# The decoder's attention over the encoder output, with scores computed twice in plain fp32 from 32-row groups of heads

**Profile.** The page is one execution under the profiler, slowest core; times in us unless marked ns, Lnnn a source line. Parts: engine busy times, 40 slices in busy tenths (PEclk is TensorE's granted clock), DMA queues, the critical chain, the costliest instruction groups (busy, mean ns, idle before and its releaser), DMA issues. The chain is left out here.

```text
span 5179.7 us, 194750 instructions
## 1 busy us (share of the span) xinstructions
PE 4545.6 (88%) x72650; PEld 2608.3 (50%) x72650; DVE 3820.0 (74%) x8367; ACT 3149.7 (61%) x5798; POOL 1301.1 (25%) x2275
## 2 busy tenths in 40 slices
PE   2648999999999999999999999998778664999968
PEld 0224555555555555555555555554333352666646
DVE  5538888888888898888888988996233353777732
ACT  0325787877777777777777877876344212444422
POOL 0553332332332332323323323320221110000000
PEclk9668999999999999999999999999899867999978
DMA  4341111111111111111111111110332103000012
GB/s 97 114 117 48 41 45 45 44 47 44 39 47 48 41 47 42 45 49 41 42 47 42 47 47 39 45 42 17 103 98 85 49 4 91 25 23 15 13 28 71
DMA packets 198674, 260.94 MB, mean 50 GB/s; under 512 B 116647, under 2 KB 155927, under 8 KB 197752
## 3 DMA queue, kind: packets, MB, share of 16 engines
q0 software_dynamic: 91136, 145.97, 11.0%
q1 hardware_dynamic: 106744, 103.53, 7.3%
HBM read 187.53 MB, written 61.49 MB: 48 GB/s over the span
## 5 line engine op out<-in xcount | busy, mean ns | idle before, releaser
L624 DVE CUSTOM_DVE_ANT_0 a_ps<-a_ps,strip 121x722 f32<-121x722 f32 (+1 forms) x3072 | 2744.9, 932 | 355.1 <-PE a_ps L675 240.8
L764 ACT ACTIVATE probs<-b_ps 121x482 f32<-121x482 f32 (+3 forms) x4608 | 2472.8, 571 | 692.9 <-PE b_ps L693 393.3
L690 PE MATMUL b_ps<-queries,keys 111*32 111x482 bf16 (+3 forms) x18432 | 1802.9, 368 | 44.7 <-PE o_ps L704 39.6
L675 PE MATMUL a_ps<-keys,queries 108*32 108x361 bf16 (+1 forms) x24576 | 1542.8, 322 | 57.2 <-DMA v_in<-d_v 30.8
L704 PE MATMUL o_ps<-probs,values 121*32 121x361 f32 x12288 | 1226.1, 467 | 0.4 <-ACT probs L764 0.4
L675 PEld LDWEIGHTS a_ps<-keys,queries 108*32 108x32 bf16 (+1 forms) x24576 | 577.1, 96 | 638.1 <-DVE tops L624 367.1
L690 PEld LDWEIGHTS b_ps<-queries,keys 111*32 111x32 bf16 (+1 forms) x18432 | 553.8, 96 | 511.4 <-ACT probs L764 275.2
L693 PE MATMUL b_ps<-band,ident 96*32 96x284 bf16 (+43 forms) x8704 | 655.2, 247 | 3.3 <-issue 3.0
L507 POOL DMA_DIRECT2D queries<-d_qp x384 | 223.7, 583 | 1246.0 <-PEq L734 1204.9
L704 PEld LDWEIGHTS o_ps<-probs,values 121*32 121x32 f32 x12288 | 381.3, 111 | 165.8 <-ACT probs L764 1.0
L624 DVE DVE_READ_ACCUMULATOR2_ANT tops<- 121x1 f32 (+1 forms) x3072 | 432.7, 141 | 1.5 <-issue 1.5
(11 more groups left out here) (238 smaller groups left out, 3375.7 us busy)
## 6 DMA issues: line engine op xcount, KB each, us to landing
band<-d_band POOLq DMA_DIRECT2D x128, 213.0 KB, 3.0
queries<-d_qp POOLq DMA_DIRECT2D x384, 67.7 KB, 2.6
keys<-d_kp POOLq DMA_DIRECT2D x384, 67.7 KB, 2.8
strip<-in_line POOLq DMA_DIRECT2D x48, 328.0 KB, 3.9
keys<-d_step POOLq DMA_DIRECT2D x128, 101.5 KB, 3.2
x_bias<-in_cross_line SPq DMA_DIRECT2D x4, 2256.2 KB
d_att<-result SPq DMA_DIRECT2D x512, 11.3 KB
d_shift<-turned SPq DMA_DIRECT2D x384, 2.2 KB
```

The lines of the kernel that those rows point to most:

```text
L624: nc.vector.tensor_tensor_reduce(out=block_ps, in0=block_ps, in1=strip[i][0:rows, x0:x0 + HALF].rearrange("p (c x) -> p c x", c=2), scale= ...
L675: last = nc.tensor.matmul(a_ps[p:p + w, 2 * half + c, 0:KC], queries[j][0:A_ROWS, KT * t + p:KT * t + p + w], keys[j][0:A_ROWS, HALF * hal ...
L690: last = nc.tensor.matmul(b_ps[p:p + w, c, 0:QL[c]], keys[j][0:ROWS, KT * t + p:KT * t + p + w], queries[j][0:ROWS, QS[c]:QS[c] + QL[c]], ...
L764: nc.scalar.activation(probs[0:rows, t % 2, QS[c]:QS[c] + QL[c]], b_ps[0:rows, c, 0:QL[c]], ACT.Exp).then_inc(exp_out, 1)
```

**Starting point.**

| | before |
|---|---|
| median of three runs | 5171.63 us |
| the profiled execution, its own time | 5181.35 us |
| its span in the profile | 5179.7 us |
| PE busy | 4545.6 us (88%) |
| DVE busy | 3820.0 us (74%) |
| ACT busy | 3149.7 us (61%) |
| POOL busy | 1301.1 us (25%) |
| mean granted clock of TensorE | 0.941 |

**Reference program.**

```python
def _rel_bias(emb, qlen, klen):              # klen = 1444, qlen = 100, MD = 128
    rp = jnp.arange(klen)[None, :] - jnp.arange(qlen)[:, None]
    bucket = jnp.where(rp < 0, jnp.minimum(-rp, MD - 1), jnp.minimum(rp, MD - 1) + MD)
    return emb[bucket].transpose(2, 0, 1)
...
memory = x                                   # encoder output, (8, 1444, 128)
y = y + _mha(yn, yn, dec_sa_in_w, dec_sa_in_b, dec_sa_out_w, dec_sa_out_b, sb)
y = y + _mha(_ln(y, dec_n2_s, dec_n2_b), memory, dec_ca_in_w, dec_ca_in_b, dec_ca_out_w, dec_ca_out_b, cb)
...
# in _mha: 16 heads of 8 channels
scores = jnp.einsum('bhqd,bhkd->bhqk', q, k) / jnp.sqrt(jnp.asarray(hd, xq.dtype))
attn = jax.nn.softmax(scores + bias[None], axis=-1)
out = jnp.einsum('bhqk,bhkd->bhqd', attn, v)
```

**Change tried.** The cross attention is written anew, and unrolled over its eight batches. Four heads share one masked copy of the queries: group g of four heads lies in array rows 32g to 32g+31, and each group has its own PSUM bank. Scores are computed twice. The first pass (`maximum`, queries by keys, 100 x 482 or 481) gives only row maxima, taken by VectorE from three rotating banks, 14 tiles ahead of the second. The second pass (`scores`, keys by queries) has keys on the partitions from the start, 121 x 400 for each group; the shift by the maximum is added by a further fp32r product of 8 rows, and the bias, nonzero only in the first two tiles once its far value is taken off, by products with the identity in two fp32r pieces. ScalarE exponentiates straight out of PSUM, 800 elements at a time. The value products take two heads at a time in four column strips, and a column of ones beside the values gives the sums of the softmax; for that the values are stored with 17 columns for two heads in place of 16. The bias table has 482 columns in place of 1,444.

```diff
-        vc, vl = (sb(f"c_{n}", [KT, NC, 4, D], fp32) for n in ("vc", "vl"))
+        vc, vl = sb("c_vc", [KT, NC, 4, H // 2, PAIR], fp32), sb("c_vl", [KT, NC, 4, D], fp32)
...
+                    dst = (lambda rows, t, many: v[0:rows, c, t:t + many, :, 0:2 * HD]) if v is vc else (
+                        lambda rows, t, many: v[0:rows, c, t:t + many, :].rearrange("p t (g x) -> p t g x", g=H // 2))
+                    for rows, t, many in [(KT, 0, full)] + ([(w - KT * full, full, 1)] if w % KT else []):
+                        last = nc.scalar.activation(dst(rows, t, many), v_ps[0:rows, D * t:D * (t + many)].rearrange("p (t g x) -> p t g x", t=many, g=H // 2), ACT.Copy)
...
-            nc.vector.memset(vc[:, NC - 1, 3, :], 0.0).then_inc(v_zero, 1)
+            nc.vector.memset(vc[:, :, :, :, :], 1.0).then_inc(v_zero, 1)
...
+XSLOTS = 3
+PAIR = 2 * HD + 1
+GROUPS = 4
+GHEADS = H // GROUPS
+X0, XC = 482, 481
+TURNS = 2 * KT + Q - 1
+AHEAD = NT + 2
+LAG = 3
+BANKS = 3
...
+        keys = [sb(f"keys{j}", [128, T]) for j in range(XSLOTS)]
+        qs = [sb(f"qs{j}", [128, GHEADS, Q]) for j in range(XSLOTS)]
+        vals = [sb(f"vals{j}", [KT, NT, H // 2 * PAIR]) for j in range(2)]
+        probs = [sb(f"probs{j}", [KT, GROUPS, GHEADS * Q]) for j in range(2)]
+        bias = sb("bias", [Q, H, X0])
+        bias_t = sb("bias_t", [KT, 2, H, Q])
+        bias_h, bias_l = sb("bias_h", [KT, 2, H, Q]), sb("bias_l", [KT, 2, H, Q])
+        tops = [sb(f"tops{i}", [Q, H, 3]) for i in range(2)]
+        shift = [sb(f"shift{i}", [128, GHEADS, Q]) for i in range(2)]
+        kept = [sb(f"kept{i}", [128, 4 * Q]) for i in range(2)]
+        s_ps = ctx.enter_context(nc.psum_tensor("x_s_ps", [128, GROUPS, 512], fp32))
+        m_ps = ctx.enter_context(nc.psum_tensor("x_m_ps", [128, BANKS, 512], fp32))
...
+            sp.dma_start(edge[:, :], m.inputs["cross_edge"].to_broadcast([128, H])).then_inc(const_in, 16)
+            sp.dma_start(masks[:, :, :], m.inputs["cross_masks"].rearrange("p (k h) -> p k h", k=2)).then_inc(const_in, 16)
+            load(0)
+            for k in range(GHEADS):
+                src = bass.AP(m.inputs["cross_line"].tensor, k * Q * (X0 + Q) + Q - 1, [[X0 + Q - 1, Q], [GHEADS * Q * (X0 + Q), GROUPS], [1, X0]])
+                sp.dma_start(bias[:, k:H:GHEADS, :], src).then_inc(bias_in[k], 16)
+            load(1)
+            for t in range(2):
+                src = bass.AP(m.inputs["cross_turn"].tensor, (1 - t) * KT + KT - 1, [[TURNS - 1, KT], [KT * TURNS, H], [1, Q]])
+                sp.dma_start(bias_t[:, t, :, :], src).then_inc(turn_in, 16)
+            load_values(0)
+            sp.dma_start(sel[:, :, :, :], m.inputs["cross_sel"].rearrange("p (k e c) -> p k e c", k=2, e=4)).then_inc(sel_in, 16)
+            load_values(1)
+            load(2)
+            for b in range(XSLOTS, B):
+                load(b)
+                load_values(b - 1)
+            load_values(B - 1)
+            sp.wait_ge(sel_in, 16)
...
+            def mask_queries(b):
+                if b >= XSLOTS:
+                    pool.wait_ge(scored, NT * (b - XSLOTS + 1))
+                nc.gpsimd.tensor_tensor(qs[b % XSLOTS][:, :, :], m.cq[:, b, :].unsqueeze(1).to_broadcast([128, GHEADS, Q]),
+                                        masks[:, 0, :].unsqueeze(2).to_broadcast([128, GHEADS, Q]), ALU.mult).then_inc(masked, 1)
+            pool.wait_ge(const_in, 32)
+            mask_queries(0)
+            for k in range(1, GHEADS):
+                pool.wait_ge(bias_in[k], 16)
+                for g in range(GROUPS):
+                    h = GHEADS * g + k
+                    nc.gpsimd.tensor_tensor(bias[:, h, :], bias[:, h, :], edge[0:Q, h:h + 1].to_broadcast([Q, X0]), ALU.subtract).then_inc(biased, 1)
+                if k == 1:
+                    mask_queries(1)
+            pool.wait_ge(turn_in, 32)
+            for t in range(2):
+                nc.gpsimd.tensor_tensor(bias_t[:, t, :, :], bias_t[:, t, :, :], edge[0:KT, :].unsqueeze(2).to_broadcast([KT, H, Q]), ALU.subtract).then_inc(turn_low, 1)
+            for t in range(2):
+                pool.wait_ge(turn_high, t + 1)
+                nc.gpsimd.tensor_tensor(bias_l[:, t, :, :].bitcast(fp32r), bias_t[:, t, :, :], bias_h[:, t, :, :], ALU.subtract).then_inc(turn_ready, 1)
...
+            def next_bank(n):
+                if n >= BANKS:
+                    pe.wait_ge(emptied, n - BANKS + 1)
+                return n % BANKS
+            def maximum(v, t, groups):
+                k, c = t // 3, t % 3
+                if t == 0:
+                    pe.wait_ge(loaded[v % XSLOTS], 16 * (v // XSLOTS + 1))
+                    pe.wait_ge(masked, v + 1)
+                lo, w = (0, X0) if c == 0 else (X0 + XC * (c - 1), XC)
+                for g in groups:
+                    bank = next_bank(place(v, t, g))
+                    nc.tensor.matmul(m_ps[0:Q, bank, 0:w], qs[v % XSLOTS][32 * g:32 * g + 32, k, :], keys[v % XSLOTS][32 * g:32 * g + 32, lo:lo + w], start=True, stop=True).then_inc(full, 1)
+            def turn(v):
+                bank = next_bank(place_turn(v))
+                pe.wait_ge(split_step, 2 * v + 2)
+                nc.tensor.transpose(m_ps[:, bank, 0:Q], pieces[:, :], m.ident[0:Q, 0:Q]).then_inc(full, 1)
+            def add_up(b):
+                bank = next_bank(place_sums(b))
+                pe.wait_ge(copied, b + 1)
+                for k in range(2):
+                    for e in range(4):
+                        last = nc.tensor.matmul(m_ps[:, bank, Q * k:Q * k + Q], sel[:, k, e, :], kept[b % 2][:, Q * e:Q * e + Q], start=(e == 0), stop=(e == 3), skip_group_check=True)
+                last.then_inc(full, 1)
+            def specials(v):
+                if v and v <= B:
+                    turn(v - 1)
+                if v >= LAG:
+                    add_up(v - LAG)
+            def scores(b, t):
+                j, n, rows = b % XSLOTS, NT * b + t, rows_of(t)
+                if t == 0:
+                    pe.wait_ge(shifted, b + 1)
+                if n:
+                    pe.wait_ge(exp_out, 2 * n)
+                if t < 2:
+                    if b == 0:
+                        pe.wait_ge(turn_ready, t + 1)
+                    for piece in (bias_h, bias_l):
+                        for g in range(GROUPS):
+                            nc.tensor.matmul(s_ps[0:rows, g, 0:GHEADS * Q], unit[0:KT, 0:rows].bitcast(fp32r),
+                                             piece[:, t, GHEADS * g:GHEADS * g + GHEADS, :].rearrange("p h x -> p (h x)").bitcast(fp32r),
+                                             start=piece is bias_h, stop=False, skip_group_check=True)
+                for g in range(GROUPS):
+                    nc.tensor.matmul(s_ps[0:rows, g, 0:GHEADS * Q], keys[j][32 * g:32 * g + 32, KT * t:KT * t + rows],
+                                     qs[j][32 * g:32 * g + 32, :, :].rearrange("p h x -> p (h x)"), start=t >= 2, stop=False, skip_group_check=True)
+                for g in range(GROUPS):
+                    last = nc.tensor.matmul(s_ps[0:rows, g, 0:GHEADS * Q], ones[32 * g:32 * g + 8, 0:rows].bitcast(fp32r),
+                                            shift[b % 2][32 * g:32 * g + 8, :, :].rearrange("p h x -> p (h x)").bitcast(fp32r), start=False, stop=True, skip_group_check=True)
+                last.then_inc(scored, 1)
+            def multiply(b, t):
+                n, rows = NT * b + t, rows_of(t)
+                pe.wait_ge(exp_out, 2 * n + 2)
+                if t == 0:
+                    pe.wait_ge(v_loaded[b % 2], 16 * (b // 2 + 1))
+                    if b:
+                        pe.wait_ge(copied, b)
+                for r in range(2):
+                    for i in range(4):
+                        p = 4 * r + i
+                        last = nc.tensor.matmul(o_ps[32 * i:32 * i + PAIR, 2 * Q * r:2 * Q * r + 2 * Q], vals[b % 2][0:rows, t, PAIR * p:PAIR * p + PAIR],
+                                                probs[n % 2][0:rows, p // 2, 2 * Q * (p % 2):2 * Q * (p % 2) + 2 * Q], start=(t == 0 and r == 0), stop=(t == NT - 1), skip_group_check=True)
+                last.then_inc(multiplied, 1)
+            pe.wait_ge(sel_in, 16)
+            pe.wait_ge(filled, 3)
+            for n in range(AHEAD):
+                maximum(n // NT, n % NT, range(GROUPS))
+                if n == NT:
+                    specials(1)
+            for n in range(B * NT):
+                ahead = n + AHEAD
+                v, t = ahead // NT, ahead % NT
+                scores(n // NT, n % NT)
+                if v < B:
+                    maximum(v, t, range(2))
+                if n:
+                    multiply((n - 1) // NT, (n - 1) % NT)
+                if v < B:
+                    maximum(v, t, range(2, GROUPS))
+                if t == 0:
+                    specials(v)
+            multiply(B - 1, NT - 1)
+            add_up(B - 1)
...
+            for n in range(B * NT):
+                rows = rows_of(n % NT)
```

(129 more changed lines are left out.)

123 lines of the change are left out of this document (42 added, 81 removed).

**Predicted.** TensorE was taken as the limit: 82 tiles x 4.0 = 328 us, plus 34, 40, 28 and 55, gives a 485 us stage in place of 690, 205 us less. Predicted 4966 us, between 4860 and 5080, chance of faster 0.88.

**After the run.** Run time went down by 3.5%.

The changed kernel takes 4988.88 us (median of four runs, 4979.8 to 4990.65) against 5170.56 us for the kernel before, measured beside it: a ratio of 0.9647, with a 95% interval of 0.963 to 0.9663, or 181.7 us less. The time lies in the range given, 22.9 us above the point.

What follows compares the result with a forecast made beforehand.

Steps and rivals of the forecast that it cites:

- Row strips overlap like column strips: Score products: those in separate row strips overlap; four exponent scores take 0.9 us, a pair of maximum scores 0.9 us.
- the case without overlap: Cross attention: row strips don't overlap; a tile takes 8.1 us, the stage about 900, the kernel 5380; chance of slower 0.10.
- TensorE stays the limit: Tile of 121 keys: TensorE takes 4.0 us with waits, VectorE under 3 us, ScalarE about 1.9 us.
- The 14 tiles of maxima ahead: Start of the stage: the first 14 tiles of maxima, run ahead, take 40 us.
- The last 14 tiles without new maxima: End of the stage: 14 tiles at 2.4 us each take 34 us.
- The bias tiles, turns and sums: Cross attention: these take 28 us over eight batches.
- Loads at the start: Start of the stage: 55 us for loads, with a third of the bias rows but the selectors queued last.

**Why the prediction was right, and which of its terms were off.**

**The cause.** The kernel got 181.7 us faster (5170.56 to 4988.88 us) because score products of 32 rows each, in different row strips, overlap on TensorE. With the new stage left as it is, but the queries masked over all 128 rows so that the score products of neither pass overlap, the kernel took 5301.62 us, 131 us slower than before the change. A tile of 121 keys took 7.45 us there and 3.58 us with strips, both at the full clock. Its stage was 313.7 us longer: 295 us from the first bias product to the last maximum, 26 us in the last 14 tiles, and 6 us less in the 14 tiles ahead. One exponent score instruction (keys by queries, the scores that ScalarE exponentiates) lasts 494 ns (median) with 32 rows and 499 ns with 128, so the strips shorten no product; they let four run at once. Dropping the turns, the copies and the chain of waits for each head pays for only part of computing every score twice; the strips pay for the rest and bring the gain.

**Row strips overlap like column strips: right.** The prediction took this from column strips in the encoder, where a product costs 0.20 us, against 0.67 us for a full product of this stage. Four exponent scores were forecast at 0.9 us and took 0.95 us, against 2.85 us with full rows: a factor of 3.0. The Trainium skill, in "TensorE: Matmul & The Clock Gate", section "Measured speedup vs the span model", gives 3.07 for four strips of 32 rows, with 512 columns; this trace agrees, with 400 columns. Two maximum products were forecast at 0.9 us and took 0.97 us, against 1.86 us: a factor of 1.9 from two strips. The forecast for the case without overlap was 8.1 us a tile, a stage of 900 us and a kernel of 5380 us; that case ran at 7.45 us, 822 us and 5301.62 us. The prediction's own terms for that stage add up to 82 x 8.1 + 14 x 4.6 + 14 x 3.6 + 28 + 55, some 861 us, not 900.

**TensorE stays the limit: right, with a part of VectorE in it.** A tile was forecast at 4.0 us and took 3.58 us. The forecast added the kinds of products up one after the other. In the trace a pair of maximum products and the first scores of the next tile start 0.01 us apart, which shortens the tile; no run prices that alone. With VectorE's reads cut to 64 columns a tile took 3.15 us, so 0.43 us of it is TensorE waiting for one of three banks; with half of the exponentials left out it stayed at 3.58 us, so the closed loop through the single set of score banks does not set it. This step was mis-sized by 82 x 0.42 = 34 us to the high side.

**Three terms were too low.** The stage was forecast at 485 us and took 508.6 us.

- The 14 tiles of maxima ahead were put at 40 us and took 54 us (4308.0 to 4362.0). TensorE ran them at the granted clock 0.50, a state that the sum had not in it. VectorE has a part too: with its reads cut to 64 columns they took 46.2 us at the same clock. What they take with strips at the full clock no run shows.
- The last 14 tiles without new maxima were put at 34 us and took 52 us. There nothing covers the exponentials: with half of them left out this part took 39 us, at a clock of 1.00. The clock fell to 0.61 between 4722 and 4748; where it stayed at 0.96 on the mean the part took 49 us, so it cost some 3 us.
- The bias tiles, turns and sums were put at 28 us for eight batches, 3.5 us each. A batch in the middle takes 51.6 us (value products at 4505.65 and, two batches on, at 4608.82), which is 12 x 3.58 = 43.0 and 8.6 us more. The bias products of two tiles alone take 3.3 us, the sums 2.0 us, and TensorE waits 1.5 us a batch (10.3 us in seven) until ScalarE has copied the result out, a wait that the sum had not in it.

The first two are short by 14 and 18 us, the third by about 36 us over seven changes of batch.

**Loads at the start: the reason right, the size a little high.** The prediction put 55 us there and said that the selectors stand last in the queue. TensorE waited 47.69 us, for just that load. With it issued first the wait was 8.73 us and the kernel took 4950.68 us, 38.2 us less: nearly all of the wait lay on the path. The wait before the change was 73.64 us, so 26 of the 182 us came from a shorter wait. The four loads of the bias table fell from 2256 to 753 KB each, which is the likely reason; no run changed that alone.

So the point was close, 4966 us against 4988.88, partly by luck, as errors of opposite sign cancelled: tiles and loads too dear by 34 and 7 us, the parts around them too cheap by 68.

**What to carry to other kernels.**

Products of 32 rows lasted as long here as products of 128 rows. Placed in four different row strips, and issued next to each other into banks of their own, four of them took a third of the time; neighbourhood and banks were not varied. Count that factor before restructuring: without it this stage, with twice the scores and no transposes, was slower than what it replaced. And look at what the first product of a stage waits for: a load that is needed only batches later was worth 38 us by its place in the queue.

**What the runs showed of the hardware that was not expected.**

With the score and shift products of all groups put in rows 0 to 31 TensorE was busy without a gap, and yet its clock stayed at 0.50 to 0.52, the level of 1.2 GHz, from 4310 to 5600 us; the kernel took 6016.52 us and a tile 14.80 us. With the same order of products over 128 rows the clock was 1.00 and a tile took 7.45 us. Four scores of 400 columns took 5.54 us in the first case and 2.85 us in the second, a ratio of 1.94, where the clocks, 1.00 and 0.51, have a ratio of 1.96. The Trainium skill, in "TensorE: Matmul & The Clock Gate", section "Why this matters for your kernels", says that a single product of 32 rows takes as long as one of 128. The traces agree: at the full clock a score instruction lasts 494 ns with 32 rows, in strips, and 499 ns with 128.

In the changed kernel the maxima ahead ran at 0.50 for all of their 54 us, with four strips in use, three banks, and waits for VectorE between. The kernel with the queries masked over 128 rows did the same tiles in 48 us, from 4304.1 to the first bias product at 4351.9, at 0.50 up to 4308 and at 1.00 from 4310 on. In this stretch the strips brought nothing. VectorE has a part in it, as with its reads cut to 64 columns the same tiles took 46.2 us at 0.50; that the lower clock took back the rest is likely, but no run shows it. From 4368 us on, 6 us after the first bias products, with scores and value products added, the clock was 0.98 to 1.00 until 4722. What of the rows, the gaps or the mix of products decides it is left open.
